# Expert 0 of a soft mixture of experts in two halves, partly inside the last attention batch

### What is the reference?

```python
x = x + self_attention(layernorm(x))              # 16 heads of 16, causal, rotary; S=100, D=256
x = x + cross_attention(layernorm(x), ctx_1024)   # 361 keys
x = x + ffn(x)

def _L0_ffn_ref(...):                             # soft mixture of experts, E=8 experts, S=128 slots each
    xn = rmsnorm(x, norm_gamma)
    sn = rmsnorm(slot_embeds, slot_norm_gamma)
    logits = jnp.einsum('bnd,esd->bnes', xn, sn)
    dispatch = jax.nn.softmax(logits, axis=1)
    combine = jax.nn.softmax(logits.reshape(b, n, e * s), axis=-1)
    slots = jnp.einsum('bnd,bnes->besd', xn, dispatch)
    h = jnp.einsum('besd,edh->besh', slots, w1) + b1[None, :, None, :]   # 256 -> 1024
    h = jax.nn.gelu(h, approximate=False)
    eo = jnp.einsum('besh,ehd->besd', h, w2) + b2[None, :, None, :]      # 1024 -> 256
    out = jnp.einsum('bmd,bnm->bnd', eo.reshape(b, e * s, DIM), combine)
```

### What does the change do?

- Expert 0's slots of batches 0 and 1 are filled inside the last batch's cross attention (`fill_early`), and six of its eight layer-1 groups are computed for these 256 columns in the last batch's chain (`half_layer`). They stay in PSUM banks that both blocks now share. The expert block fills only what is left (`fill_last`), computes the second half of the six groups and two whole groups (`layer_1_first`), and does expert 0's four layer-2 batches in one run, with the dispatch transposes and slots of expert 1 behind them.
- Token logits of batches 0 and 1 and their maxima move forward into the cross attention; the maxima of batches 2 and 3 are made in two halves and joined later.
- w1 of expert 0 is split in four parts, on ScalarE and VectorE, during the last batch; w2 of expert 0 during attention too, rounded in four parts on ScalarE, its rest in eight parts on GpSimd. VectorE's split of w2 in expert 0 goes.
- The order of stages inside a cross-attention step changes: value products come in adjacent pairs (pv0 pv1, pv2 pv3, ...). The transposes of slot embeddings are made in pairs of stages, two per step, instead of one per step.
- Some buffers of attention and of the experts share storage.

```diff
-        xa = places("pv11 mx0 mx1 max back mx2 st0 mx3 st1 mx4 pv0 mx5 st2 pv1 o mx6 xn st3 pv2 mx7 q st4 pv3 mx8 st5 pv4 mx9 out qT pv5 st6 st7 mx10 mx11 st8 pv6 pv7 st9 mx12 slots pv8 mx13 st10 pv9 mx14 st11 pv10 mx15")
+        xa = places("pv11 mx0 mx1 max back mx2 st0 mx3 st1 mx4 st2 pv0 pv1 early_slots o mx5 st3 xn mx6 st4 pv2 pv3 mx7 q st5 mx8 st6 pv4 pv5 mx9 out qT st7 mx10 st8 pv6 pv7 mx11 st9 mx12 slots st10 pv8 pv9 mx13 mx14 st11 pv10 mx15")
...
+            def fill_early(b):
+
+                pe.wait_ge(firstT_ready, b + 1)
+                if b < 2:
+                    pe.wait_ge(c_shift_ready, B)
+                else:
+                    pe.wait_ge(slots_left, DC)
+                for c in range(DC if b < 2 else 1):
+                    at = c * 2 * P + b % 2 * P
+                    mm = pe.matmul(p_x[:, at:at + P], xn_tokens[:, b, c * P:(c + 1) * P], dispatchT[:, b, :], start=True, stop=True)
+                mm.then_inc(slots_made, 1)
+
+            def half_layer(m):
+
+                if m == 0:
+                    pe.wait_ge(slots_left, DC)
+                    pe.wait_ge(w_left, W_XO + PARTS)
+                    pe.wait_ge(max_ready, 2)
+                if m == 4:
+                    pe.wait_ge(c_o_raw_ready, B)
+                to = halves_banks[m][:, m % 2 * 2 * P:m % 2 * 2 * P + 2 * P]
+                cols = slice(m * P, (m + 1) * P)
+                w_of = lambda t, c: t[:, c * HID:(c + 1) * HID][:, cols]
+                three_passes(to, [(w_of(w, c), a[:, c, 0:2 * P]) for c in range(DC) for w, a in (
+                    (w1_hi, slots_hi), (w1_lo, slots_hi), (w1_hi, slots_lo))])
...
-            route_part += [(only(turn, token_logits, b), 0, place) for b, ((turn, place), _) in enumerate(FILLING)]
+            cross_part += [(only(B - 1, token_logits, 0), 1, xa["pv1"] + 0.001), (only(B - 1, token_logits, 1), 1, xa["pv7"] + 0.001),
+                           (only(B - 1, fill_early, 0), 1, xa["st11"] + 0.001), (only(B - 1, fill_early, 1), 1, xa["st11"] + 0.002),
+                           (only(B - 1, half_layer, 0), 2, xa["pv11"] + 0.001), (only(B - 1, half_layer, 1), 2, xa["back"] + 0.0015),
+                           (only(B - 1, half_layer, 2), 2, xa["o"] + 0.0015), (only(B - 1, token_logits, 2), 2, xa["out"] + 0.002),
+                           (only(B - 1, half_layer, 3), 2, xa["out"] + 0.003), (only(B - 1, fill_early, 2), 2, xa["out"] + 0.004),
+                           (only(B - 1, half_layer, 4), 2, xa["out"] + 0.005)]
+            route_part += [(only(B - 1, half_layer, 5), 0, rt["xn"] + 0.001), (only(B - 1, token_logits, B - 1), 0, xa["back"] + 0.002)]
...
+            cross_part += [(only(B - 1, find_max, 0), 1, xa["pv1"] + 0.002), (only(B - 1, find_max, 1), 1, xa["pv7"] + 0.002),
+                           (only(B - 1, leave_early), 1, xa["st11"] + 0.003), (only(B - 1, find_half_max, 2, 0), 2, rt["moments"] + 0.01),
+                           (only(B - 1, find_half_max, 2, 1), 2, rt["scale"] + 0.01)]
+            cross_part += [(only(B - 1, leave_w1, i), 1, xa[f"st{3 * i}"] + 0.001) for i in range(PARTS)]
...
+            cross_part += [(only(1, round_w2, i), 1, xa[f"st{3 * i}"] + 0.002) for i in range(PARTS)]
+            cross_part += [(only(2, round_w1, i), 1, xa[f"st{2 * i + 5}"] + 0.002) for i in range(PARTS)]
...
-            def leave_w1():
-                pool.wait_ge(w_rounded, W_1)
-                pool.wait_ge(c_v_made, NK * B)
-                pool.tensor_tensor(w1_lo[:], stage_1f, w1_hi[:].bitcast(F32), ALU.subtract)
+            def leave_w2(i):
+                pool.wait_ge(w_rounded, W_2 + i // 2)
+                pool.wait_ge(c_sT_made, UNITS * 2)
+                cols = slice(WP // 2 * i, WP // 2 * (i + 1))
+                pool.tensor_tensor(first["w2_lo"][:, cols], stage_2f[:, cols], first["w2_hi"][:, cols].bitcast(F32), ALU.subtract)
...
-                             (only(B - 1, leave_w1), 2, xa["mx15"])])], *STEPS)
+                             *((only(2, leave_w2, i), 1, xa["mx2"] + 0.001 * i) for i in range(2 * PARTS))])], *STEPS)
...
+            def layer_1_first(m):
+
+                whole = m in WHOLE
...
+                if m == 7:
+                    pe.wait_ge(h_ready, 2 * 6)
+                to = WHOLE[m][:, 0:R] if whole else LATE[m]
+                of = slice(0 if whole else HALF, R)
...
-            fill_slots(0, 0)
-            fill_slots(0, 1)
+            fill_last(0)
+            fill_last(1)
+            logits(1)
+            layer_1_first(0)
+            layer_1_first(1)
             spread_nmax()
-            for e in range(E):
+            for m in range(2, HC):
+                layer_1_first(m)
+            for b in range(B):
+                layer_2(0, b)
+            transpose_dispatch(1)
+            combine_batch(0, 0)
+            combine_batch(0, 1)
+            fill_slots(1, 0)
+            fill_slots(1, 1)
+            combine_batch(0, 2)
+            for e in range(1, E):
...
+            for m in range(6):
+                gelu(m, 0, m, EARLY[m], slice(0, HALF))
+                if m == 2:
+                    act.wait_ge(nmax_spread, 1)
+                    act.copy(nmax_row[:].rearrange("p b s -> p (b s)"), p_c[:, 0:N]).then_inc(nmax_ready, 1)
+            for m, frm in WHOLE.items():
+                act.wait_ge(h_made, m + 1)
+                gelu(m, 0, m, frm[:, 0:R], slice(0, R))
+            for m in range(6):
+                gelu(HC + m, 0, m, LATE[m], slice(HALF, R))
```

More of the change, by code:

```diff
@@ L91, in token_max, with half_token_max @@
 def token_max(dve, nmax, logits, b):
-    return dve.tensor_reduce(nmax[:, b:b + 1], logits[0:S].rearrange("s a n -> s (a n)"), X, ALU.max, negate=True)
+    return dve.tensor_reduce(nmax[:, b, :], logits[0:S], X, ALU.max, negate=True)
+def half_token_max(dve, nmax, logits, b, half):
+    return dve.tensor_reduce(nmax[:, b, half:half + 1], logits[0:S, half, :], X, ALU.max, negate=True)
 def expert_rows(shared):
@@ L135, in attention_and_routing @@
         t_cos = first["shared"][2]
-        w_o_hi = sb("w_o_hi", [P, DC, D], F32R)
-        w_o_lo = sb("w_o_lo", [P, DC, D], F32R)
+        w_o_hi, w_o_lo, xw_v_hi, xw_v_lo = (part(first["w2_hi"], DC * D * i, D) for i in range(4))
+        slots_hi, slots_lo = first["slots_hi"], first["slots_lo"]
         kept_logits, dispatch, dispatchT = expert_rows(first["shared"])
@@ L241, in attention_and_routing @@
         filled = sem("filled")
-        cleared = sem("cleared")
+        cleared = first["cleared"]
         w_rounded = sem("w_rounded")
@@ L349, in attention_and_routing @@
         firstT_ready = sem("firstT_ready")
+        slots_made, slots_rounded, slots_left = (first[n] for n in ("slots_made", "slots_rounded", "slots_left"))
         block = ctx.enter_context(nc.Block())
@@ L485, in _ @@
             stages([(0, [(s_place_q, 0, sa["k"]), (load_slots, 2, sa["mx3"])]),
-                    (CONTEXT, [(load_context, -1, cx["v2"])]), (CROSS, [(c_place_q, -1, xa["qT"]), (only(B - 1, load_w1), 1, xa["slots"])])], *STEPS)
+                    (CONTEXT, [(load_context, -1, cx["v2"])]), (CROSS, [(c_place_q, -1, xa["qT"]), (only(1, load_w1), 1, xa["slots"])])], *STEPS)
         @block.tensor
@@ L1077, in find_max, with find_half_max, leave_w1, leave_early @@
                 dve.wait_ge(logits_made, b + 1)
-                token_max(dve, first["nmax"], (p_s2, p_e2)[b % 2], b).then_inc(max_ready, 1)
+                token_max(dve, first["nmax"], p_s2, b).then_inc(max_ready, 1)
+            def find_half_max(b, half):
+                dve.wait_ge(logits_made, b + 1)
+                half_token_max(dve, first["nmax"], p_e2, b, half).then_inc(max_ready, 1)
+            def leave_w1(i):
+                dve.wait_ge(w_rounded, W_2 + PARTS + i)
+                dve.wait_ge(c_v_made, NK * B)
+                cols = slice(WP * i, WP * i + WP)
+                dve.tensor_tensor(w1_lo[:, cols], stage_1f[:, cols], w1_hi[:, cols].bitcast(F32), ALU.subtract).then_inc(w_left, 1)
+            def leave_early():
+                dve.wait_ge(slots_rounded, DC)
+                for c in range(DC):
+                    dve.scalar_tensor_tensor(out=slots_lo[:, c, 0:2 * P], in0=p_x[:, c * 2 * P:(c + 1) * 2 * P], scalar=first["gamma_col"][:, c:c + 1],
+                                             in1=slots_hi[:, c, 0:2 * P].bitcast(F32), op0=ALU.mult,
+                                             op1=ALU.subtract).then_inc(slots_left, 1)
             def bias_low_k():
@@ L1398, in experts @@
         w1_hi, w1_lo = (first[n][:].rearrange("p (c n) -> p c n", c=DC) for n in ("w1_hi", "w1_lo"))
-        w2_hi = sb("w2_hi", [P, HC, D], F32R)
-        w2_lo = sb("w2_lo", [P, HC, D], F32R)
+        w2_hi, w2_lo = (first[n].rearrange("p (c n) -> p c n", c=HC) for n in ("w2_hi", "w2_lo"))
         y = sb("y", [S, B, EW])
@@ L1443, in experts @@
         c_ready = sem("c_ready")
-        slots_made = sem("slots_made")
-        slots_rounded = sem("slots_rounded")
```

(73 more changed lines are left out.)

218 lines of the change are left out of this document (134 added, 84 removed).

### What does the profiler show before the change?

The page is one execution under the profiler, slowest core; times in us unless marked ns, Lnnn a source line. Parts: engine busy times, 40 slices in busy tenths (PEclk is TensorE's granted clock), DMA queues, the critical chain, the costliest instruction groups (busy, mean ns, idle before and its releaser), DMA issues.

```text
span 434.8 us, 7407 instructions; the slowest of 8 cores (429.9 to 434.8 us)
## 1 busy us (share of the span) xinstructions
PE 389.4 (90%) x2796; PEld 329.9 (76%) x2796; DVE 278.4 (64%) x525; ACT 226.7 (52%) x413; POOL 118.1 (27%) x143
## 2 busy tenths in 40 slices
PE   0767989987899999965999999999999999999895
PEld 0556868766576766643899898998998989989694
DVE  6656565666767777366656767568676586766634
ACT  3425544645244444641692855937559375593550
POOL 7642302235203000022016061160611605106330
PEclk9898989998799999995899999999999999999899
DMA  7841141140100000020222302223022230220001
GB/s 188 197 105 40 36 110 60 39 134 4 38 20 20 19 20 2 11 88 11 99 98 102 105 14 97 99 99 107 10 100 98 97 110 11 100 97 2 1 2 38
DMA packets 17415, 28.56 MB, mean 66 GB/s; under 512 B 10860, under 2 KB 13596, under 8 KB 15204
## 3 DMA queue, kind: packets, MB, share of 16 engines
q1 hardware_dynamic: 17380, 28.09, 21.9%
HBM read 24.40 MB, written 0.41 MB: 57 GB/s over the span
## 4 chain that ended last, share of the span: by engine, by line
PE 50%; POOL 1%; DVE 1%; issue 0%; ACT 0%
PE ex_p_e L1554 21%; PE ex_p_h L1539 20%; PE ex_p_c L1570 2%; PE ex_p_x L1520 2%; PE ex_p_l L1520 2%; PE ex_p_l L1502 2%; PE ex_p_l L1510 1%; POOL ex_eo_lo L1785 1%; POOL ex_eo_hi L1783 0%; DVE ex_y L1664 0%; DVE ex_eo L1660 0%; DVE ex_slots_lo L1629 0%; ACT ex_slots_hi L1734 0%; PE ex_p_c L1564 0%; DVE x_all L1671 0%
## 5 line engine op out<-in xcount | busy, mean ns | idle before, releaser
L1554 PE MATMUL ex_p_e<-ex_w_hi,ex_h_hi 128*128 128x256 f32 x256 | 72.5, 283 | 0.0
L1554 PE MATMUL ex_p_e<-ex_w_hi,ex_h_lo 128*128 128x256 f32 x256 | 71.9, 281 | 0.0
L1554 PE MATMUL ex_p_e<-ex_w_lo,ex_h_hi 128*128 128x256 f32 x256 | 71.8, 281 | 0.0
L1637 DVE TENSOR_TENSOR ex_h_lo<-ex_h,ex_h_hi 128x512 fp32r<-128x512 f32 x64 | 43.5, 698 | 26.6 <-ACT ex_h_hi L1744 26.5
L1743 ACT ACTIVATE ex_h<-ex_p_h,b 128x512 f32<-128x512 f32 x64 | 44.1, 689 | 24.8 <-PE ex_p_h L1539 18.6
L1539 PE MATMUL ex_p_h<-ex_slots_hi,w_lo 128*128 128x512 f32 x128 | 51.3, 401 | 0.0
L1539 PE MATMUL ex_p_h<-ex_slots_lo,w_hi 128*128 128x512 f32 x128 | 51.2, 400 | 0.0
L1539 PE MATMUL ex_p_h<-ex_slots_hi,w_hi 128*128 128x512 f32 x128 | 51.0, 399 | 0.0
L1554 PEld LDWEIGHTS ex_p_e<-ex_w_hi,ex_h_lo 128*128 128x128 f32 x256 | 48.3, 188 | 0.4
L1554 PEld LDWEIGHTS ex_p_e<-ex_w_hi,ex_h_hi 128*128 128x128 f32 x256 | 48.3, 189 | 0.3
L1554 PEld LDWEIGHTS ex_p_e<-ex_w_lo,ex_h_hi 128*128 128x128 f32 x256 | 48.3, 188 | 0.0
(11 more groups left out here) (275 smaller groups left out, 891.6 us busy)
## 6 DMA issues: line engine op xcount, KB each, us to landing
w_raw<-in_ffn_w_dram SPq DMA_DIRECT2D x16, 1024.0 KB, 4.9
shared<-in_ctx_t_dram SPq DMA_DIRECT2D x4, 362.0 KB, 3.7
b<-in_ffn_b_dram SPq DMA_DIRECT2D x8, 128.0 KB, 2.8
w_raw<-in_ffn_slots_dram SPq DMA_DIRECT2D x1, 1024.0 KB, 6.7
qm_hi<-s_q_hi SPq DMA_DIRECT2D x16, 50.0 KB, 2.0
qm_lo<-s_q_lo SPq DMA_DIRECT2D x16, 50.0 KB, 2.0
qm_hi<-c_q_hi SPq DMA_DIRECT2D x16, 50.0 KB, 2.0
qm_lo<-c_q_lo SPq DMA_DIRECT2D x16, 50.0 KB, 2.0
```

The lines of the kernel that those rows point to most:

```text
L1554: mm = pe.matmul(p_e[b % 2][:, 0:D], a[:, m, rows], w[:, m, :], start=m == 0 and n == 0, stop=m == HC - 1 and n == 2)
L1637: dve.tensor_tensor(h_lo[:, m, :], h[:, (HC * e + m) % 3, :], h_hi[:, m, :].bitcast(F32), ALU.subtract).then_inc(h_split, 1)
```

### How fast was the old version?

| what | value |
|---|---|
| time, median of 3 runs | 453.04 us (437.35 to 474.58) |
| the profiled execution's own time | 436.64 us |
| its span on the slowest core | 434.8 us (cores 429.9 to 434.8) |
| busy: TensorE / VectorE / ScalarE / GpSimd | 389.4 / 278.4 / 226.7 / 118.1 us |
| 160 to 165 us (last cross-attention batch): TensorE busy | 5.00 us of 5 |
| 190 to 200 us: TensorE busy, granted clock | 3.31 us of 10, 0.75 |
| 200 to 240 us: TensorE busy, granted clock | 37.93 us of 40, 0.89 |
| four products of token logits at full clock | 1.16 us |
| eight GELU groups of expert 0, two activations each | 0.69 us per activation |

### Did it help?

The edit saved 3.0% of the run time.

The changed kernel takes 426.25 us (median of 4 runs, 424.47 to 426.48) beside 446.81 us (437.35 to 474.58) of the kernel before: a ratio of 0.970, 95% interval 0.963 to 0.978. The upper runs of before are of a slower state of the chip which the ratio leaves out; ten later runs of before have a median of 437.75 us, and beside that the changed kernel is 11.5 us faster.

What follows compares the result with a forecast made beforehand. TensorE was taken to set the time, except in the serial chain between the last output projection and expert 0. Terms -4.1, -1.2, -5.4, -3.2, +3.9 and +1.3 sum to -8.7 us from 437: 428.5 us, range 420 to 441 us.

Steps and rivals of the forecast that it cites:

- The held multiply: Chain behind the last batch's output projection: removing GpSimd's whole w1 split frees a one-column VectorE multiply taking 4.22 us, -4.1 us.
- The clock: Chain's end before expert 0: about 3 us of products in the shortened gap should keep TensorE's clock up, -1.2 us.
- Expert 0: First expert: half-width groups and fewer slot fills gain, new TensorE waits cost 3 us; this part together gives -5.4 us.
- the half groups: Expert 0, first-layer to second-layer product, 11.2 us: six of eight groups lose half their width, -4.2 us.
- fewer slot fills: Expert 0 up to layer 1: three fills instead of eight, together with expert 1's logits moved, about -4 us.
- new waits: Expert 0: 28 ScalarE activations and expert 1's slots filled only after all second-layer work, 3 us of TensorE waits.
- that of the logits: Before expert 0's layer 1: expert 1's logits no longer stand behind the slot fills, part of about -4 us.
- Value pairs: Cross attention: two value products alone cost 0.38 us each, a pair 0.55 us; four new pairs in four batches, -3.2 us.
- What is paid: Token logits, four fills and two half groups in TensorE's full stretch or beside the chain, +3.9 us; split pieces, +1.3 us.
- The way to the other side: Eight GpSimd w2 pieces hold VectorE's maxima and expert 1's late slots add waiting: about 440 us; slower had chance 0.09.

### Why was the prediction right in its direction and short in its size?

The prediction was 428.5 us, 8.7 us less than before, in a range of 420 to 441 us; the kernel takes 426.25 us, 3.0% less than before (interval 2.2 to 3.7%), or 11.5 us less than the 437.75 us that ten later runs of the kernel before have as their median.

**The main cause.** The 11 us are made up of several parts. The largest single one is the end of the last batch, and it was forecast: from the last addition to x to the expert block the kernel takes 8.4 us instead of 13.8. GpSimd's one large subtraction, which held a one-column multiply of the serial chain for 4.22 us, is gone, and six half-width groups of layer 1 fill TensorE's waits. With such a subtraction (w2's rest) put back behind the last batch, the changed kernel takes 432.6 us instead of 426.3. With the subtraction away but the six half groups done behind the chain it takes 429.6 us. Two parts that look like side matters gave 3.3 and 3.5 us when put alone into the kernel before: one combine of expert 6 two groups later (434.5 us) and the new places of slots and w2 in memory (434.2 us), beside 437.8 us. Their gains overlap, as behind expert 6 each of them keeps TensorE's clock up, the second on six cores of eight. No run took the subtraction out of the kernel before alone.

**The held multiply, forecast -4.1 us: right.** From the last addition to x to the last token normalise the kernel takes 2.8 us instead of 7.0. In the run with the subtraction put back, GpSimd worked from 194.23 for 4.54 us, and the multiply that began at 195.72 ended when GpSimd did, while a statistics instruction and a maximum over PSUM kept their usual 0.43 and 0.68 us. The Trainium skill, "SBUF — State Buffer", section "SBUF: two separate sides", has it as an exclusive lock between VectorE and GpSimd, held for a whole instruction, that VectorE needs for two SBUF inputs while GpSimd reads SBUF. The trace agrees: the two instructions ended within 0.1 us of each other, here and in the kernel before.

**The clock, forecast -1.2 us at the chain's end: right, and not the whole.** The stretch to the expert block is 5.6 instead of 6.8 us, at a granted clock of 1.00 instead of 0.50. With the large subtraction put back, the same instructions in the same order took 7.6 us at a granted clock of 0.53, so 2 us of this stretch hang on the clock; the net is 1.2 us, as products of a half group now stand in it too. But TensorE is busy for 3.3 us of the 5.6 us, and the clock falls right behind: 0.85 over the next 11.3 us, in which the last slot fills, the logits of expert 1 and the first three products of layer 1 run at the lower level, 1.2 GHz. "The clock should stay up" held for one stretch and failed for the next.

**Expert 0, forecast -5.4 us: the step that was most in error.** It was forecast as 8.2 us gained up to layer 2 (4.2 by the half groups, 4 by fewer slot fills and by logits of expert 1 that no longer stand behind them) and 3 us of new waits behind it, which makes 5.2 us and not quite the 5.4 us of the sum. Up to layer 2 it became 6.4 us (17.7 to 11.3 us), in two parts. Up to the first product of layer 1 the slowest cores of both traces take 3.2 instead of 6.5 us. The step that failed here is that of the logits: in both kernels they stand between the fills and layer 1, and they take 2.15 us now, at the lower clock, against 1.20 us before. From there to layer 2 it is 8.1 instead of 11.2 us. The halves themselves brought what was forecast, as their 36 products follow each other by 0.12 us at full clock instead of 0.233; but 0.8 us of products that spread the row maxima, which stood ahead of layer 1 before, now stand in this stretch, and its first three products run at the lower clock. TensorE is busy for all of these 11.3 us, so it does not wait for ScalarE's many activations. What came back behind layer 2 was 3.9 us, against the 3 us forecast. All four layer-2 batches now come before expert 1's slots, and nothing is left to cover the chain: TensorE is busy for 5.09 of the 8.5 us before expert 1's layer 1. It waits 1.62 us for GpSimd's rest of the first expert output, 0.58 us for an addition and 1.21 us for the slots. The first wait is again the shared access, the other way round (timelines of GpSimd and VectorE in the changed kernel):

```profile
224.73 2.50 POOL L1973 CAST ex_eo_hi<-ex_eo 128x258 fp32r<-128x258 f32 x1
```
```profile
224.69 2.29 DVE L1803 TENSOR_TENSOR w_lo<-w_raw,w_hi 128x2048 fp32r<-128x2048 f32 x1 [0.48 <-ACT w_hi L1927]
```
```profile
228.19 0.33 PE L1699 MATMUL p_q_c<-ex_eo_hi,ex_combine_hi 128*100 128x258 f32 x1 [1.62 <-POOL ex_eo_lo L1975]
```

The cast, 0.40 us elsewhere in this stretch, starts 0.04 us behind VectorE's split of w1 and takes 2.50 us. It is so once in every expert but the last, on every core: all 56 casts of this kind that began under the split ended 0.3 us behind it. Net, expert 0 gave -2.5 us by the median of the cores and -3.0 us by their mean, as three cores of the kernel before had a longer time at the lower clock there.

**Value pairs, forecast -3.2 us: right for what they save.** The paired order alone shortened the four cross-attention steps, which run at full clock, by 3.5 us, and with the slot embeddings transposed in two steps instead of four it is 3.5 us as well. What the forecast did not have is the stretch ahead of them, from the first self-attention output to the last. It takes 57.2 us before, 54.4 with the pairs alone (the kernel then takes 434.0 us) and 57.5 with the slot stages moved too (436.9 us). TensorE's waits there are much the same, and the time at the lower clock is not: 10.2 to 17.1 us on the cores before, 3.4 to 13.7 with the pairs alone, 10.2 on every core with both. So the full order gave 3.2 us in attention, all of it in the steps at full clock. Why the clock fell less with the pairs alone is not shown.

**What is paid (token logits, fills, half groups and split pieces in the full stretch), forecast +5.2 us: nearly right.** Against the kernel before with only the new order of attention's stages, attention in the changed kernel is 5.9 us longer (58.3, 16.5, 17.9, 16.2, 13.4 against 57.5, 16.3, 17.3, 15.3, 10.0 us). 2.5 us of it are the half groups (10.9 us for the last stretch with the halves behind the chain), and 0.6 us the GpSimd pieces of w2 (17.3 instead of 17.9 us up to the cross output of batch 1 without them).

**What the prediction had not at all: -6 us in experts 1 to 7.** The change moves one number in a list (`AFTER`, from 1 to 3, a line that the excerpt of the diff leaves out), the group behind which expert 6's last combine stands, and the prediction has no term for it; alone it takes the step from expert 6 to expert 7 from 29.9 to 26.2 us. And it put the new storage at nothing, where the middle experts take 27.0 instead of 27.3 us each, with the same instructions in the same order. More than half of the 11 us lie in these two terms. The terms that were forecast add up to 5.1 us (2.8 more in attention, 5.4 and 2.5 less behind it), where 8.7 us had been forecast; the time came out below the forecast because of what the sum left out.

**The way to the other side.** The fear was of GpSimd's eight pieces of w2 and of waits before expert 1's layer 1. Both are there, with 0.6 us and 3.9 us, and are smaller than what the rest brings.

Not settled: why the products are faster with slots and w2 in other places (no run here moved one of them alone), and why the clock stays up behind the wait of expert 6 on some cores and not on others.

### What carries over to other kernels?

Look for a small VectorE instruction with a duration far above its neighbours' and for a large GpSimd instruction that ends with it; if the small one is on a chain, moving or cutting the large one is worth the time that it held the small one, here 4.1 us of 4.49. Filling a wait of TensorE with work that is due anyway can pay twice, by the work and by the clock, but ask what covered the next chain before the order was changed. And price every line of a diff, constants and buffers too: here the two least visible ones gave 3.3 and 3.5 us alone. Last, look at all cores before a gain of 1 or 2 us is put down to an edit: how long the clock stays low behind the same idle time differed by core, and moved a stretch by up to 2.2 us.

### What did the runs show of the hardware?

- A GpSimd subtraction of 128x2048 held a VectorE multiply of two SBUF operands until its own end (4.22 and 3.07 us for a one-column operation that takes 0.16 us), and left VectorE's statistics and PSUM maxima alone; a VectorE subtraction of 2.29 us likewise held a GpSimd cast to 2.50 us, 0.40 us elsewhere.
- The step between 512-column products was 0.233 us on average with slots and w2 in buffers of their own and 0.228 us in the shared ones, on all eight cores, at a granted clock of 1.00 in both.
- A wait of 1.93 us on TensorE behind expert 6 was followed by 3.4 us at the lower clock on all eight cores, and the two together cost 3.7 us. With only the storage changed, a wait of 1.99 us at the same place was followed by it on two of eight cores.
- In one execution of the kernel before, behind the same idle time, the clock was at the lower level for 3.5 to 3.8 us of the expert block on five cores and for 8.6 to 10.1 us on three, and up to expert 0's layer 2 they took 17.7 and 19.2 to 19.9 us.
